# TensorE's order from the planning run, K/Q/transpose evictions on either engine, and the loads of the start on one queue

## The diff under test

TensorE's order is now taken from the planning run as well: it keeps three queues, scores (S), values (V) and single passes of the groups (G), each in its old order, and takes the head that can start first; a head that stands later in the old order gets a penalty of 0.3 us and may be at most 60 places ahead. The planning run is repeated six times, with the times of TensorE's work in the round before as deadlines, and the shortest is kept. ScalarE and VectorE may wait for a more urgent task that is due soon. Evictions of K and Q of chunks 0 to 2 and of T 0 to 11 go to whichever of ScalarE and VectorE is ready; those of chunk 3 and the later T are VectorE's. B stays on ScalarE. Weights are stored in halves that are contiguous per partition, and all loads of the start but x tiles 0 to 3 and two small ones stand on GpSimd's queue in one fixed order. Of the diff, the removed body of the old planning run and small repetitions are left out.

```diff
...
+AHEAD, PATIENCE = 60, 0.3
+ROUNDS, HOLD = 6, 0.15
...
-def on_act(lab):
-
-    return (lab[0] == "B" or (lab[0] in ("K", "Q") and lab[1] == 0)
-            or (lab[0] == "T" and (lab[1] < 4 or lab[1] >= NT + 12)))
+def either(lab):
+
+    return lab[0] in ("K", "Q") and lab[1] < 3 or lab[0] == "T" and lab[1] < 12
...
-        pe += ([("S", g) for g in s["st"]] + (av if s["first"] else []) + [("G",) + f for f in s["fill"]]
+        pe += ([("S", g) for g in s["st"]] + (av if s["first"] else [])
+               + [("G", lab, k, k + 1) for lab, k0, k1 in s["fill"] for k in range(k0, k1)]
...
-                us = {"B": 0.3, "T": 0.65}.get(what, 0.67) + (0.4 if what == "T" and on_act(lab) else 0.0)
-                task("act" if on_act(lab) else "dve", ("E", lab), us, ("D", lab), *more)
+                us = {"B": 0.3, "T": 0.65}.get(what, 0.67)
+                task("any" if either(lab) else "act" if what == "B" else "dve", ("E", lab), us, ("D", lab), *more)
...
-            task("dma", ("dma", "x", n), 7.5 + 1.4 * n if n < 4 else (37.0, 39.0, 46.0)[n - 4] if n < 7 else 5.0, n >= 7 and ("A", n - 3))
+            task("dma", ("dma", "x", n), (5.4, 8.4, 10.4, 12.4)[n] if n < 4 else (48.0, 56.0, 58.0)[n - 4] if n < 7 else 5.0, n >= 7 and ("A", n - 3))
...
-    for name, us in (("wka", 18.5), ("wqa", 26.0), ("wva", 35.0), ("wkb", 43.0), ("wqb", 50.0), ("wvb", 58.0), ("g", 58.0)):
+    for name, us in (("wka", 19.0), ("wqa", 26.0), ("wva", 34.0), ("wkb", 40.0), ("wqb", 47.0), ("wvb", 54.0), ("g", 62.0)):
...
+    def latest(pe_at):
+
+        late = {}
+        for k in tasks:
+            stack = [] if k in pe_at or k in late else [k]
+            while stack:
+                k = stack[-1]
+                todo = [u for u in users[k] if u not in late and u not in pe_at]
+                if todo:
+                    stack += todo
+                else:
+                    late[k] = min([pe_at.get(u, late.get(u)) for u in users[k]] + [1e4]) - tasks[k][1] - 0.12
+                    stack.pop()
+        return late
+
+    def run(late, seen):
+
+
+        left = {k: len(of) for k, (_, _, of) in tasks.items()}
+        ready = {k: 0.0 for k in tasks}
+        could, coming, order = {}, {}, {}
+        for e in ("act", "dve"):
+            could[e], order[e] = [], []
+            coming[e] = sorted((seen[k], k) for k in tasks if tasks[k][0] in (e, "any") and k in seen)
+        begun, pe_at, mode = set(), {}, None
+
+        heads = {what: [(i, k) for i, k in enumerate(pe) if k[0] == what][::-1] for what in "SVG"}
+        free = {"pe": 0.0, "act": 0.0, "dve": 0.0}
+
+        def length(k, engine):
+
+            return tasks[k][1] + (0.4 if engine == "act" and k[0] == "E" and k[1][0] == "T" else 0.0)
+
+        def finish(k, t):
+            more = [(k, t)]
+            while more:
+                k, t = more.pop()
+                for u in users[k]:
+                    ready[u] = max(ready[u], t)
+                    left[u] -= 1
+                    if left[u] == 0:
+                        arrive(u, more)
+
+        def arrive(u, more):
+            engine, us, _ = tasks[u]
+            if engine in ("dma", "end"):
+                more.append((u, ready[u] + us))
+            elif engine != "pe":
+                for e in could if engine == "any" else [engine]:
+                    could[e].append(u)
+
+        for k, (engine, us, of) in tasks.items():
+            if not of:
+                more = []
+                arrive(k, more)
+                for x, t in more:
+                    finish(x, t)
+        while any(heads.values()) or could["act"] or could["dve"]:
+            starts = []
+            first = min([q[-1][0] for q in heads.values() if q], default=0)
+            for what, q in heads.items():
+                if q and left[q[-1][1]] == 0 and q[-1][0] < first + AHEAD:
+                    wait = PATIENCE if q[-1][0] > first else 0.0
+                    starts.append((max(free["pe"] + wait, ready[q[-1][1]]), "pe" + what))
+            for engine in could:
+                if could[engine]:
+                    starts.append((max(free[engine], min(ready[k] for k in could[engine])), engine))
+            t, engine = min(starts)
+            if engine[:2] == "pe":
+                k = heads[engine[2]].pop()[1]
+                t += 0.09 if k[0] != mode else 0.0
+                mode, pe_at[k] = k[0], t
+                free["pe"] = t + tasks[k][1]
+                finish(k, free["pe"] + 0.17)
                 continue
...
+            k = min((k for k in could[engine] if ready[k] <= t), key=lambda k: (late[k], ready[k]))
+            end = t + length(k, engine)
+            soon = coming[engine]
+            while soon and (soon[0][1] in begun or soon[0][0] <= t):
+                soon.pop(0)
+            hold = [at for at, u in soon[:12] if at < end - HOLD and u not in begun and late[u] < end
+                    and late[u] < late[k]]
+            if hold and late[k] > end + 1.0:
+                free[engine] = hold[0]
+                continue
+            for e in could if tasks[k][0] == "any" else [engine]:
+                could[e].remove(k)
+            begun.add(k)
             order[engine].append(k)
+            free[engine] = end
+            finish(k, end + 0.12)
+        assert len(begun) == sum(e in ("act", "dve", "any") for e, _, _ in tasks.values())
+        return free["pe"], order, pe_at, ready
+
+    best, pe_at, seen = None, {k: 0.6 * i for i, k in enumerate(pe)}, {}
+    for _ in range(ROUNDS):
+        end, order, pe_at, seen = run(latest(pe_at), seen)
+        if best is None or end < best[0]:
+            best = end, order, sorted(pe_at, key=pe_at.get)
+    return best[1]["act"], best[1]["dve"], best[2]
 
 
 PLAN = make_plan()
-ACT_ORDER, DVE_ORDER = make_orders(PLAN)
+ACT_ORDER, DVE_ORDER, PE_ORDER = make_orders(PLAN)
...
+BY_ACT = {w[1] for w in ACT_ORDER if w[0] == "E"}
...
-    dwq = nc.dram_tensor("wq", [D, D], F32, kind="ExternalInput").ap()
-    dwk = nc.dram_tensor("wk", [D, D], F32, kind="ExternalInput").ap()
-    dwv = nc.dram_tensor("wv", [D, D], F32, kind="ExternalInput").ap()
+    dwq = nc.dram_tensor("wq", [2, 128, FT * 512], F32, kind="ExternalInput").ap()
+    dwk = nc.dram_tensor("wk", [2, 128, FT * 512], F32, kind="ExternalInput").ap()
+    dwv = nc.dram_tensor("wv", [2, 128, FT * 512], F32, kind="ExternalInput").ap()
...
-            return (s_eva if on_act(lab) else s_evd), EVICT_AT[lab]
+            return (s_eva if lab in BY_ACT else s_evd), EVICT_AT[lab]
...
-            s.wait_ge(s_w["wk_a"], 16)
-            load_bv(0)
-            s.wait_ge(s_w["wq_a"], 16)
-            load_x(4)
-            load_x(5)
-            s.wait_ge(s_w["wv_a"], 16)
-            load_x(6)
-            load_bv(1)
-            s.dma_start(out=g1s[:, :].rearrange("p (t n) -> p t n", t=4),
-                        in_=dg1.rearrange("(t p) n -> p t n", p=128)).then_inc(s_g, 16)
-            s.dma_start(out=g2s[:, :].rearrange("p (t n) -> p t n", t=4),
-                        in_=dg2.rearrange("(t p) n -> p t n", p=128)).then_inc(s_g, 16)
...
-            def weight(dst, src, c0, c1, got):
-                g.dma_start(out=dst[:, :].rearrange("p (t f) -> p t f", t=FT)[:, :, c0:c1],
-                            in_=src.rearrange("(t p) f -> p t f", p=128)[:, :, c0:c1]).then_inc(got, 16)
+            def weight(dst, src, half, got):
+                g.dma_start(out=dst[:, half * 4096:(half + 1) * 4096], in_=src[half]).then_inc(got, 16)
+
+            def load_bv(half):
+                g.dma_start(out=bvB[:, half * 512:(half + 1) * 512],
+                            in_=dbv[:, half * 512:(half + 1) * 512].partition_broadcast(128)).then_inc(s_bv[half], 16)
+
+            def load_x(n):
+                dst, got, _ = x_tile(n)
+                g.dma_start(out=dst, in_=dx[n * 128:(n + 1) * 128, :]).then_inc(got, 16)
 
 
             g.iota(B1[:, :], [[1, DEC_W]], base=-384, channel_multiplier=-1,
                    allow_small_or_imprecise_dtypes=True).then_inc(s_grid, 1)
             g.wait_ge(s_x0[0], 16)
-            weight(Wk, dwk, 0, 512, s_w["wk_a"])
-            weight(Wq, dwq, 0, 512, s_w["wq_a"])
-            weight(Wv, dwv, 0, 512, s_w["wv_a"])
-            weight(Wk, dwk, 512, 1024, s_w["wk_b"])
-            weight(Wq, dwq, 512, 1024, s_w["wq_b"])
-            weight(Wv, dwv, 512, 1024, s_w["wv_b"])
+            weight(Wk, dwk, 0, s_w["wk_a"])
+            weight(Wq, dwq, 0, s_w["wq_a"])
+            load_bv(0)
+            weight(Wv, dwv, 0, s_w["wv_a"])
+            weight(Wk, dwk, 1, s_w["wk_b"])
+            weight(Wq, dwq, 1, s_w["wq_b"])
+            load_x(4)
+            weight(Wv, dwv, 1, s_w["wv_b"])
+            load_x(5)
+            load_bv(1)
+            load_x(6)
+            g.dma_start(out=g1s[:, :].rearrange("p (t n) -> p t n", t=4),
+                        in_=dg1.rearrange("(t p) n -> p t n", p=128)).then_inc(s_g, 16)
```

(72 more changed lines are left out.)

## The program it belongs to

```python
# x: (8, 2048, 1024) f32; 16 heads of 64; one batch row per core
x = x + attn(layernorm(x)); x = x + ffn(layernorm(x))

def attn(x):
    Q, K, V = (proj(Wq, bq), proj(Wk, bk), proj(Wv, bv))
    scores = jnp.einsum('bhnd,bhmd->bhnm', Q, K) / jnp.sqrt(jnp.float32(dk))
    scores = scores + power_law_mask(N, 0.25)   # -inf above the diagonal, -0.25*ln(i-j) below it
    attn = jax.nn.softmax(scores, axis=-1)
    return jnp.einsum('bhnm,bhmd->bhnd', attn, V) @ Wo + bo

def ffn(x):   # W_real, W_imag (512 x 512) are unfolded from the small tensors G1, G2
    out_real = x_real @ W_real.T - x_imag @ W_imag.T + bias_real
    out_imag = x_real @ W_imag.T + x_imag @ W_real.T + bias_imag
```

## Where the time went without the edit

| | before |
|---|---|
| time, median of 3 (range) | 609.34 us (607.87 to 610.75) |
| time of the profiled execution | 608.56 us |
| its span on the slowest core; on all cores | 606.9 us; 599.6 to 606.9 us |
| TensorE matmul busy | 511.7 us (84%) |
| VectorE busy | 474.4 us (78%) |
| ScalarE busy | 370.5 us (61%) |
| mean granted clock of the cores | 0.975 to 0.983 |
| weight-load queue (software_dynamic) | 11888 packets, 25.17 MB |
| idle TensorE before V projections (L1016) / K, Q projections (L1006) | 22.9 / 9.4 + 14.0 us |

### Profiler output for the unedited kernel

One profiled execution on the slowest core, in us unless ns is written; L12 is line 12 of the kernel. 1 busy time (PEld: TensorE's weight loads), 2 busy tenths in 40 slices (PEclk: granted clock), 3 DMA queues, 4 the chain that ended last, 5 costly groups with the idle time before them and its releaser, 6 DMA issues.

```text
span 606.9 us, 16665 instructions; the slowest of 8 cores (599.6 to 606.9 us)
## 1 busy us (share of the span) xinstructions
PE 511.7 (84%) x6058; PEld 249.9 (41%) x6144; DVE 474.4 (78%) x840; ACT 370.5 (61%) x508; POOL 36.2 (6%) x44
## 2 busy tenths in 40 slices
PE   2783877979989879888888899878999998999987
PEld 1341333344444334434434444344454444444443
DVE  5461688999999997997776587777888888888682
ACT  3621553467667665776676577657777777777220
POOL 5000000000000000000000011010111111111020
PEclk9997897999999997998999899999999999999999
DMA  8999313000021001001000009665466555565855
GB/s 191 155 217 201 55 36 105 2 2 2 3 70 37 3 1 36 3 2 57 15 2 2 1 3 145 136 143 137 121 154 147 140 139 127 136 148 124 202 102 177
DMA packets 20511, 52.77 MB, mean 87 GB/s; under 512 B 1744, under 2 KB 8912, under 8 KB 20432
## 3 DMA queue, kind: packets, MB, share of 16 engines
q0 software_dynamic: 11888, 25.17, 25.8%
q1 hardware_dynamic: 8544, 26.53, 13.0%
HBM read 51.69 MB, written 8.39 MB: 99 GB/s over the span
## 4 chain that ended last, share of the span: by engine, by line
PE 55%; DVE 14%; issue 11%; ACT 10%; DMA 8%; DVEq 0%; ACTq 0%; another core or an unknown queue 0%; SPq 0%; POOLq 0%
PE gp L1006 13%; PE stP L1070 9%; PE gp L1046 7%; PE pv L1094 7%; ACT PT L946 7%; PE gp L1056 6%; PE gp L1016 5%; DMA xrot<-x 3%; DMA Wo<-wo 3%; PE pr L1100 3%; DVE PT L813 3%; PE gp L994 2%; DVE attnT L830 1%; DVE V L718 1%; PE gp L1035 1%
## 5 line engine op out<-in xcount | busy, mean ns | idle before, releaser
L946 ACT ACTIVATE PT<-stP,negc 128x1024 bf16<-128x1024 f32 (+1 forms) x320 | 300.1, 982 | 129.4 <-PE stP L1072 128.7
L813 DVE TENSOR_TENSOR PT<-PT,decay 128x1024 bf16<-128x1024 bf16 (+1 forms) x320 | 191.8, 605 | 44.3 <-ACT PT L946 42.5
L1094 PE MATMUL pv<-PT,V 128*32 128x256 bf16 (+3 forms) x2560 | 101.6, 261 | 2.5 <-DVE PT L813 2.0
L1070 PE MATMUL stP<-QT,KT 64*128 64x512 bf16 (+1 forms) x320 | 91.4, 352 | 10.2 <-ACT PT L946 9.8
L1072 PE MATMUL stP<-QT,KT 64*128 64x512 bf16 (+1 forms) x320 | 91.9, 353 | 0.0
L1016 PE MATMUL gp<-Wv,xnT 128*128 128x512 bf16 x232 | 63.2, 396 | 22.9 <-DVE V L718 12.0
L1100 PE MATMUL pr<-PT,ones 128*32 128x256 bf16 (+3 forms) x1280 | 81.6, 260 | 0.0
L1006 PE MATMUL gp<-xnT,Wq 128*128 128x512 bf16 x249 | 63.4, 387 | 14.0 <-DMA Wq<-wq 9.6
L1094 PEld LDWEIGHTS pv<-PT,V 128*32 128x32 bf16 x2560 | 59.1, 97 | 37.8 <-issue 35.5
L1006 PE MATMUL gp<-xnT,Wk 128*128 128x512 bf16 x237 | 64.3, 401 | 9.4 <-DVE xnT L706 3.0
L1046 PE MATMUL gp<-Wo,attnT 128*128 128x512 bf16 x237 | 58.3, 379 | 9.5 <-DVE x L740 3.1
(11 more groups left out here) (67 smaller groups left out, 451.7 us busy)
## 6 DMA issues: line engine op xcount, KB each, us to landing
xrot<-x SPq DMA_DIRECT2D x24, 512.0 KB, 5.3
x<-bfn POOLq DMA_DIRECT2D x16, 512.0 KB, 5.9
out<-outb SPq DMA_DIRECT2D x16, 512.0 KB, 4.6
xrot<-bo POOLq DMA_DIRECT2D x12, 512.0 KB, 6.2
xfirst<-x SPq DMA_DIRECT2D x4, 512.0 KB, 6.4
Wk<-wk POOLq DMA_DIRECT2D x2, 1024.0 KB, 26.3
Wq<-wq POOLq DMA_DIRECT2D x2, 1024.0 KB, 35.1
Wv<-wv POOLq DMA_DIRECT2D x2, 1024.0 KB, 43.7
```

The source lines that it names most:

```text
L813: v.tensor_mul(pt, pt, decay[:, off + no:off + 512].unsqueeze(1).to_broadcast([128, 2, 512 - no])).then_inc(s_pm, 1)
L946: a.activation(p_tile(g, no), st_tile(g, no), AF.Exp, bias=negc[:, c * 8 + p % 2 * 4 + p // 2:][:, 0:1]).then_inc(s_exp, 1)
L1070: t.matmul(stP[g % 2][:, no:512], KT[0:64, ks:ks + 128], QT[0:64, qs + no:qs + 512], start=True, stop=True, tile_position=(0, 0))
L1094: t.matmul(pv[x:x + 32, half * 256 + no // 2:(half + 1) * 256], V[:, vo + h * 64 + half * 32:vo + h * 64 + half * 32 + 32], p_part(g, h, a ...
```

## Expected

TensorE was taken to bound most of the kernel, VectorE being fuller between 150 and 300 us. Loads 7, evictions 6 and order 8, less 2 for switching, gave 19 us: 609 - 19 = 590 us, range 575 to 603 us.

## On the chip

The edit saved 5.6% of the run time.

| | before | after |
|---|---|---|
| time, median (range) | 609.34 us (607.79 to 610.75, 5 runs) | 575.25 us (571.32 to 576.70, 5 runs) |
| ratio to before, 95% interval | | 0.9439 (0.9408 to 0.9470) |
| span of the slowest core | 606.9 us | 569.8 us |
| mean granted clock of the cores | 0.975 to 0.983 | 0.991 to 0.999 |
| weight-load queue (software_dynamic) | 11888 packets, 25.17 MB | 7328 packets, 28.05 MB |

The kernel became 5.6% faster, 34 us where 19 were forecast. (The median of 575.25 us lies at the low end of the range, 575 to 603.) Medians and ratios in this document leave out the runs in the chip's second, slower state, in which the cores of one die have a lower granted clock, and the ratios are computed from the single runs and not from the medians.

What follows compares the result with a forecast made beforehand.

Steps and rivals of the forecast that it cites:

- TensorE bounds, and a gain can come only from its waits: Most of the kernel: TensorE 84% busy, its work unchanged; VectorE fuller between 150 and 300 us.
- The 15 us of waiting at the very start: Start of the kernel: about 15 us of TensorE's waits that the change would leave as they are.
- The 95 us of waits: Whole span: some 95 us in which TensorE waits, the only source of a gain.
- The term for the order, 8 us less 2 for switching: TensorE's short waits, at most 1.7 us each: 8 us gained, less 2 us for switching between kinds of work.
- the two waits that the forecast named: TensorE's waits for VectorE's bank eviction before V projections, 12.0 us, and for exp before scores, 9.8 us.
- the 2 us for switching: TensorE's new order: 2 us lost to more switching between kinds of work.
- The loads, 7 us: Start: second half of Wq 5 to 7 us earlier, other ready work before what is missing; about 7 us gained.
- its case of a slower kernel: Wrong landing times, projections ahead of ready scores, exps delayed on ScalarE cost over 10 us: about 615 us; slower, 0.06.
- The evictions, 6 us: Half of the 32 K and Q evictions of chunks 1 and 2 move to ScalarE, worth about 6 us.
- the 12 us of VectorE's time: Where VectorE is fullest: 12 us of work it loses when half of 32 evictions, 0.74 us each, go to ScalarE.
- The prediction named the lower clock for one wait only: After the 9.6 us wait for Wq's second half: eight passes take 3.57 us, at mean granted clock 0.86.
- the three places: Where TensorE's waits could shrink: loads about 7 us, evictions about 6 us, order 8 us less 2 us.

## Afterwards

### Why the prediction was right, and where its sum was too small

**What set the outcome.** The main cause of the 34 us is TensorE's order. With that order put back and all else of the change kept, the kernel took 599.40 us, 0.9889 of the time before; with it, 0.9439. Putting back the fixed evictions alone or the old loads alone cost less (0.9713 and 0.9616). Alone, with the old loads and the fixed evictions, the order still gave 0.9760 (592.52 us). The lists of ScalarE and VectorE change with it, since one run plans all three, but planned anew around the old order they gave nothing (1.0021, interval 0.9985 to 1.0058). What it removes are short waits: TensorE's idle time in the span is 74.5 us without it and 49.8 us with it, and where all of the change is absent it is 76.9 to 80.2 us on the cores with complete records. Where the old order stood 1.42 us for the eviction of a bank and then computed two scores, the planned one computed the two scores in that time and waited 0.18 and 0.52 us.

**"TensorE bounds, and a gain can come only from its waits": right in the main.** Of the gain some 30 us are idle time. The other 5 us or so are busy time that fell, from 520.6 to 525.0 us before to 516.0 to 520.0 us after, which is put down to the clock below. The 15 us of waiting at the very start stayed (15.0 us), as forecast. The 95 us of waits that the forecast counted were too many: the core it read lacks 86 matmul records (its row of seven passes in 1.89 us is one of eight), and cores with complete records show 77 to 80 us.

**The term for the order, 8 us less 2 for switching: too small, and the step of the sum that failed most.** Measured against the same kernel with the old order it is 0.9889 - 0.9439 = 0.045 of 607 us, some 27 us, and by itself against the same planning without it 0.026, some 16 us. The prediction discounted it because the waits are short, at most 1.7 us, and planned durations would be off by that much. Of the 24.8 us of idle time that the order took away beside the other parts, the two waits that the forecast named gave 12: those for exp fell from 12.4 to 5.6 us and those for V banks from 11.2 to 6.2 us. The other 13 us lay in small waits that it did not add up, for other banks and for transposes, in more than a dozen groups. On top of the idle time comes the clock: TensorE was at half clock for 20.6 us with the old order and for 8.3 us with the planned one. And durations vary little: a mask multiplication took 0.684 to 0.685 us in the mean in every kernel, a V eviction 0.688 to 0.689 us. That this is why the list holds on the chip is argued, not shown. Nothing was seen of the 2 us for switching: TensorE's busy time was 522.6 us with the old order and 520.0 us with the planned one.

**The loads, 7 us: near in size beside the rest, wrong as something that adds up by itself.** The mechanism was right, its size was not: the second half of Wq was expected some 5 to 7 us earlier and landed 14.1 us earlier (58.8 to 44.7 us). It is used from 51.3 us instead of 59.0, the wait of 9.6 us is gone, and eight passes take 1.90 us instead of 3.57. The Trainium skill, "Trainium Kernel Development and Optimization", section Key Constraints, says that DMAs issued from the queues of different engines all run on the same 16 DMA engines and interleave. The trace agrees as far as it goes: with the x tiles and the value bias behind or between the weights in one queue, and no longer beside them, the median from issue to landing of Wq's halves fell from 35.1 to 26.9 us at the same 1024 KB each, and x tiles 4 to 6, which landed at 35.2 to 44.4 us before, landed at 46.3 to 56.8 us. The packets became fewer at the same time (11888 to 7328 on that queue), and no run here tells the layout from the order in the queue.

With the loads put back the kernel took 583.71 us, so beside the other parts they are worth 0.018 of the time, some 11 us. But the new loads alone made the kernel before slower, 611.20 us, 1.0079. They brought the attention 16 us ahead by the end of chunk 1, and all of it was lost after that: VectorE had put off the 56 steps that build Wf as its least urgent work, they have to end before the first output tile of chunk 2 may be written over their buffers, and TensorE stood 16.4 us for them. The forecast itself gives the loads once 7 us and once 10 us, in its case of a slower kernel.

**The evictions, 6 us: right in place and direction, too small.** With fixed evictions the kernel took 590.11 us, 0.9713, so freeing them is worth 0.027, some 17 us, beside the new order and the new loads. Of the 60 evictions that were free to go, ScalarE took 42 where the old rule gave it 20. The prediction priced the 12 us of VectorE's time, and that size was right: its busy time fell from 474.4 to 462.0 us. It did not see that VectorE's least urgent work has a hard end in the middle of the kernel: with fixed evictions and new loads VectorE was busy 174.6 of 180 us between 60 and 240 us, the steps of Wf piled up, and TensorE stood for 3.7 and 4.3 us in turn. In the changed kernel the last of these steps starts at 232.7 us instead of 252.4, and exp 96 to exp 144 takes 70.0 us instead of 85.8.

**Why the parts do not add up.** From the kernel before, the three parts alone make about -16 us (order, against the same planning), +5 us (loads) and an amount that was not tried (free evictions alone). Together they make -34 us. The last step of Wf marks the limit. In the five kernels with fixed evictions it starts at 252.4 to 261.3 us, though the attention reached the end of chunk 1 anywhere from 212.7 to 239.4 us; in the three with free evictions it starts at 222.5 to 232.7 us. Time won ahead of such a deadline is lost again in great part as long as the engine that has to meet it is full; the free evictions give VectorE the room, and the earlier start and the better order can then be kept to the end.

**The clock.** Where TensorE stood for 16.4 us in the kernel with the new loads alone, the granted clock was 0.50 from 252 to 266 us, which is the level of 1.2 GHz, though TensorE worked again from 265.0 us; the first eight matmuls of the values after the wait took 0.62 us in place of 0.40. The Trainium skill, "TensorE: Matmul & The Clock Gate", section "What's actually happening", says that the gate follows how busy the engine has been and that the throttled state is the default. On the first of the two the trace agrees. Short waits stand ahead of such stretches too: in the kernel before, TensorE ended waits of 1.7, 1.0 and 1.1 us at 221.3, 225.7 and 228.0 us, and the mean clock from 228.3 to 235.2 us was 0.51, with TensorE busy all of that time. On the slowest cores the half level covers 30.7 us before, 20.6 us with the order put back, 34.1 us with the new loads alone, and 8.3 us after. The busy time goes with it: among the cores of the kernel before with complete records, those with 20.5 us at the half level are busy 520.6 and 520.8 us, those with 27.3 us are busy 523.1 to 525.0 us. So the 5 us of busy time are what the clock gave back, by an estimate from these cores. The prediction named the lower clock for one wait only.

**The way to a slower kernel that was named, wrong landing times and exps delayed by evictions on ScalarE, did not come.** The landing times set for planning were close: 47.0 us assumed and 44.7 us measured for Wq's second half, which TensorE used at 51.3 us without a wait. And ScalarE, at 75.0 of 100 us between 200 and 300 us, still had room; waits for exp became shorter.

**The range held by luck.** The median of 575.25 us is a quarter of a microsecond inside the range of 575 to 603 us, and two of the five runs lie below it (571.32 and 574.73 us). The direction and the three places were forecast; all three prices were too small when each part is taken out of the whole (27, 17 and 11 us for 6, 6 and 7), and had these three sizes added up, the gain would have been 55 us, outside the range. That they do not add up was not forecast.

**Open.** Free evictions alone were not tried, nor the kernel with the new loads alone and the steps of Wf given an earlier place, which would say how much of its 16 us could be kept without moving work off VectorE.

### What to carry to other kernels

When several engines follow fixed lists, plan all the lists in one run, that of the bottleneck engine too: a wait of one microsecond is worth filling if something independent is ready, since what is filled in starts the work of the other engines earlier. Before pricing an earlier start, look for background work with a hard end on the engine that is fullest; an early start meets that end with the work undone. Try the parts of a change alone and left out: here the loads were worth -11 us beside the others and +5 us alone.

### What the runs showed of the hardware

- A wait of TensorE of 16.4 us left its first eight matmuls of the values at 0.62 us instead of 0.40; a wait of 9.6 us left eight passes at 3.57 us instead of 1.90. Before the change, waits of 1.7, 1.0 and 1.1 us, ending at 221.3, 225.7 and 228.0 us, stood ahead of 6.9 us at a mean granted clock of 0.51. In the changed kernel, with no wait over 2.6 us behind the start, the mean clock of the cores was 0.991 to 0.999.
- The six cores with complete matmul records had TensorE busy 520.6 to 525.0 us before and 516.0 to 520.0 us after, for the same 6144 matmuls: the time at the lower clock shows in the busy time.
- Mean durations on VectorE were the same in all eight kernels, whatever ran beside them: 0.684 to 0.685 us for a mask multiplication of 128x1024 bf16, 0.688 to 0.689 us for an eviction of 128x512 f32.
